# The first pass of a fused adaLN block: how h, the weight remainders and the rope parts are shared out

### What does this kernel compute?

```python
mod = (_silu(L0_c) @ L0_wmod).reshape(L0_c.shape[0], 6, 1, -1)
sa, ca, ga, sb, cb, gb = (mod[:, 0], mod[:, 1], mod[:, 2], mod[:, 3], mod[:, 4], mod[:, 5])
ga = (2 * (ga >= 0) - 1) * jnp.maximum(jnp.abs(ga), 0.25)
gb = (2 * (gb >= 0) - 1) * jnp.maximum(jnp.abs(gb), 0.25)
h = _layernorm(x, axis=-1) * (1 + ca) + sa
x = x + ga * attention(h)       # 16 heads of 16, latent k and v, rope parts from h
h = _layernorm(x, axis=-1) * (1 + cb) + sb
x = x + gb * ffn(h)             # silu(h W1') * (h W3'), Walsh-Hadamard, W2'
```

### Which lines change?

- h of sequence 0: ScalarE writes the high parts straight from PSUM, with the modulation applied; VectorE writes h_raw from PSUM and subtracts to get the remainders, which GpSimd did before. The product for the latent and the rope rows no longer waits for the remainders before its first four terms.
- GpSimd makes both the high part and the remainder of wb, where ScalarE made the high part.
- Rope: VectorE adds once, ScalarE rounds the sum to its high part.
- The gates: ScalarE moves the raw gates out of PSUM in the first pass; VectorE's four steps are done one per step in steps 0 to 3 of the second pass, and the gates are sent to DRAM there.
- Filler products, whose results nobody reads: three on the first loaded tensor ahead of the modulation, one behind the query weights, one behind every maximum tile of the first pass.

```diff
@@ -112,7 +112,7 @@
-        gate_sign, gate_row = inv[0:B, 0, :], inv[0:B, 1, :]
+        gate_in, gate_row, gate_sign = inv[0:B, 0, :], inv[0:B, 1, :], attn[0:B, 0, :]
...
@@ -199,7 +200,7 @@
             "k0": (SCB, [(h_ready, 1)]), "v0": (MISC, [(lo_done, 1)]), "q1": (SCB + 2, [(kv_lo_done, 1), (rope_mul, 2)]),
-            "k1": (PVB, [(w_hi_done, 3), (wq_lo_done, 1)]), "v1": (SCB, [(lo_done, 2)]), "maxT0": (MISC, [(v_evac, 1)]),
+            "k1": (PVB, [(w_hi_done, 2), (wq_lo_done, 1)]), "v1": (SCB, [(lo_done, 2)]), "maxT0": (MISC, [(v_evac, 1)]),
         }
@@ -396,6 +397,10 @@
                     wait(sp, attn_lo_done, DT * (k.b - 1) + 1)
+                if k.kinds == SECOND:
+                    sp.wait_ge(gate_sb, 1)
+                    sp.dma_start(gates_dram, gate_row).then_inc(gates_sent, 16)
+                    sp.wait_ge(gates_sent, 16)
                 if k.cur:
@@ -425,14 +430,11 @@
                 if k.kinds == FIRST:
-                    sp.wait_ge(gate_sb, 1)
-                    sp.dma_start(gates_dram, gate_row).then_inc(gates_sent, 16)
                     sp.wait_ge(mod_psum, 2)
                     sp.dma_start(hada[:, :], hada_in).then_inc(hada_sb, 16)
-                    sp.wait_ge(gates_sent, 16)
 
@@ -466,6 +468,13 @@
 
+            def warm_up(times):
+
+                for _ in range(times):
+                    nc.tensor.matmul(ps[:, MAXB, 0:first.shape[1]], ident, first[:, :], start=True, stop=True)
+
+            pe.wait_ge(first_in_sb, 16)
+            warm_up(3)
             pe.wait_ge(silu_c, 1)
@@ -538,9 +547,11 @@
                     wait(pe, h_hi_done, DT * (k.b + 2))
+                    pairs = [(w[:, t, :], h[:, t, :]) for w, h in terms_of((wkr_hi, wkr_lo), (h_hi, h_lo)) for t in range(DT)]
+                    product(ps[:, bank, :], pairs[0:2 * DT], len(pairs))
                     wait(pe, h_lo_done, DT * (k.b + 2))
-                    pairs = [(w[:, t, :], h[:, t, :]) for w, h in terms_of((wkr_hi, wkr_lo), (h_hi, h_lo)) for t in range(DT)]
-                    last = product(ps[:, bank, :], pairs, len(pairs))
+                    for i, (w, h) in enumerate(pairs[2 * DT:]):
+                        last = nc.tensor.matmul(ps[:, bank, :], w, h, start=False, stop=i == DT - 1)
                 elif name[0] == "q":
@@ -580,18 +591,18 @@
                         query_weights()
+                        warm_up(1)
                     if k.kinds == FIRST and s == 3:
                     if k.kinds == FIRST and s == 5:
-                        pe.wait_ge(w_hi_done, 2)
-                        pe.wait_ge(w_lo_done, 2)
+                        pe.wait_ge(wb_lo_done, 1)
                     if k.kinds == FIRST and s == 6:
                     if k.kinds == FIRST and s == 10:
-                        pe.wait_ge(gate_sb, 1)
+                        pe.wait_ge(gate_moved, 1)
                         later_modulation()
@@ -627,6 +638,10 @@
                             tile(j)
+                        if tile is max_tile and ahead and k.kinds == FIRST:
+                            bank, count = (SCB, 2) if s < 13 else (PVB, 4)
+                            wait(pe, lo_done, count)
+                            nc.tensor.matmul(ps[:, bank, :], wkr_hi[:, 0, :], h_hi[:, 0, :], start=True, stop=True)
 
@@ -685,9 +700,6 @@
             nc.scalar.copy(flat(wkr_hi[:, :, :]), wkr_raw).then_inc(w_hi_done, 1)
-            act.wait_ge(wb_in_sb, 16)
-            nc.scalar.copy(flat(wb_hi[:, :, :]), wb_raw[:, :]).then_inc(w_hi_done, 1)
-
             def modulate(i, bank, columns):
@@ -721,6 +733,8 @@
                             nc.scalar.dma_start(to.bitcast(f32), source.bitcast(f32)).then_inc(stack_loaded[0], 16)
+                        act.wait_ge(gate_psum, 1)
+                        nc.scalar.copy(gate_in, ps[0:B, SCB + 1, :]).then_inc(gate_moved, 1)
                     if k.kinds == FIRST and s == 10:
@@ -732,7 +746,7 @@
                                 copy_pv(k.b, s // TT - 1)
-                        if s in (1, 2) and j == 0:
+                        if s in (1, 2) and j == 0 and k.kinds != FIRST:
                             h_hi_part(k.b + 1, s - 1)
@@ -763,11 +777,19 @@
                     wait(act, mod_sb, 2 * (part + 1))
+                    if k.kinds == FIRST:
+                        wait(act, h_ready, n)
+                        nc.scalar.activation(h_hi[:, n, :], ps[:, bank, :], ACT.Identity,
+                                             scale=mod_t[:, 0, 2 + n:3 + n], bias=mod_t[:, 0, n:n + 1]).then_inc(h_hi_done, 1)
+                        return
                     modulate(n, bank, mod_t[:, 0 if k.ffn else k.b + 1, 4 * part:4 * part + 4])
                     nc.scalar.copy(kv[0:LAT, :], ps[0:LAT, bank, :]).then_inc(kv_hi_done, 1)
+                    if k.kinds == FIRST:
+                        act.wait_ge(rope_added, 1)
+                        nc.scalar.copy(r_hi[:, :], rope_c[0:PART, :]).then_inc(rhi_done, 1)
                 elif name[0] in "qk":
@@ -864,18 +886,19 @@
 
-            def guarded_gates():
-
-                dve.wait_ge(gate_psum, 1)
-                gate_in, gate_tmp = ps[0:B, SCB + 1, :], ps[0:B, MAXB + 2, :]
-                nc.vector.tensor_scalar(gate_tmp, gate_in, 0.0, 2.0, ALU.is_ge, ALU.mult).then_inc(gate_step, 1)
-                dve.wait_ge(gate_step, 1)
-                nc.vector.tensor_scalar(gate_sign, gate_tmp, -1.0, None, ALU.add).then_inc(gate_step, 1)
-                dve.wait_ge(gate_step, 2)
-                nc.vector.tensor_tensor(gate_tmp, gate_in, gate_sign, ALU.mult).then_inc(gate_step, 1)
-                dve.wait_ge(gate_step, 3)
-                nc.vector.scalar_tensor_tensor(out=gate_row, in0=gate_tmp, scalar=0.25, in1=gate_sign,
-                                               op0=ALU.max, op1=ALU.mult).then_inc(gate_sb, 1)
+            def guarded_gates(step):
+
+                wait(dve, gate_step, step)
+                if step == 0:
+                    dve.wait_ge(gate_moved, 1)
+                    nc.vector.tensor_scalar(gate_row, gate_in, 0.0, 2.0, ALU.is_ge, ALU.mult).then_inc(gate_step, 1)
+                elif step == 1:
+                    nc.vector.tensor_scalar(gate_sign, gate_row, -1.0, None, ALU.add).then_inc(gate_step, 1)
+                elif step == 2:
+                    nc.vector.tensor_tensor(gate_row, gate_in, gate_sign, ALU.mult).then_inc(gate_step, 1)
+                else:
+                    nc.vector.scalar_tensor_tensor(out=gate_row, in0=gate_row, scalar=0.25, in1=gate_sign,
+                                                   op0=ALU.max, op1=ALU.mult).then_inc(gate_sb, 1)
 
@@ -912,10 +935,10 @@
                     if k.kinds == FIRST and s == 3:
-                        dve.wait_ge(w_hi_done, 3)
+                        dve.wait_ge(w_hi_done, 2)
                         nc.vector.tensor_tensor(flat(wq_lo[:, :, :]), ps[:, PVB, :], flat(wq_hi[:, :, :]).bitcast(f32), ALU.subtract).then_inc(wq_lo_done, 1)
-                    if k.kinds == FIRST and s == 6:
-                        guarded_gates()
+                    if k.kinds == SECOND and s < 4:
+                        guarded_gates(s)
                     if k.kinds == FIRST and s == 10:
@@ -959,22 +982,32 @@
                 n = int(name[-1]) if name[-1].isdigit() else 0
-                if name == "kvrope":
+                if name == "hT1" and k.kinds == FIRST:
+                    dve.wait_ge(mod_sb, 2)
+                    wait(dve, misc_full, k.used(name) + 1)
+                    for i in (1, 0):
+                        wait(dve, h_hi_done, 1 - i)
+                        nc.vector.tensor_scalar(h_raw[:, i, :], ps[:, FIRST_BANKS[f"hT{i}"][0], :], mod_t[:, 0, 2 + i:3 + i], mod_t[:, 0, i:i + 1],
+                                                ALU.mult, ALU.add).then_inc(h_ready, 1)
+                    dve.wait_ge(h_ready, DT)
+                    for i in range(DT):
+                        dve.wait_ge(h_hi_done, i + 1)
+                        nc.vector.tensor_tensor(h_lo[:, i, :], h_raw[:, i, :], h_hi[:, i, :].bitcast(f32), ALU.subtract).then_inc(h_lo_done, 1)
+                elif name == "kvrope":
                     wait(dve, rlo_done, k.b + 1)
                     nc.vector.tensor_tensor(rope_s[:, :], ps[LAT + PART:P, bank, :], trig[LAT + PART:P, :], ALU.mult).then_inc(rope_mul, 1)
+                    if k.kinds == FIRST:
+                        turned = rope_c[0:PART, :]
+                        dve.wait_ge(rope_mul, 2)
+                        nc.vector.tensor_tensor(turned, turned, rope_s[:, :], ALU.add).then_inc(rope_added, 1)
                     wait(dve, kv_hi_done, k.b + 2)
                     if k.kinds == FIRST:
-                        turned = rope_c[0:PART, :]
-                        dve.wait_ge(rope_mul, 2)
-                        nc.vector.tensor_tensor(r_hi[:, :], turned, rope_s[:, :], ALU.add).then_inc(rhi_done, 1)
                         dve.wait_ge(rhi_done, 1)
```

(15 more changed lines are left out.)

### What does the profiler show before the change?

One profiled execution on the slowest core, in us unless ns is written; L12 is line 12 of the kernel. 1 busy time (PEld: TensorE's weight loads), 2 busy tenths in 40 slices (PEclk: granted clock), 3 DMA queues, 4 the chain that ended last, 5 costly groups with the idle time before them and its releaser, 6 DMA issues.

```text
span 806.4 us, 12329 instructions
## 1 busy us (share of the span) xinstructions
PE 783.2 (97%) x4228; PEld 538.8 (67%) x4228; DVE 518.0 (64%) x926; ACT 443.9 (55%) x854; POOL 385.1 (48%) x299
## 2 busy tenths in 40 slices
PE   4799999999999999999999999999999999999997
PEld 4465555555655655655655654479888898988987
DVE  2888878778788788788778775683533425343242
ACT  2256777677687677677677687652423234242331
POOL 4283656655655655755754741453241423334111
PEclk9779999999999999999999999999999999999999
DMA  6422332422322322322322324001010101101010
GB/s 187 129 69 83 89 86 84 108 67 83 107 68 90 101 67 91 100 67 69 97 67 75 90 73 166 27 22 34 7 33 0 33 0 33 33 0 33 0 33 27
DMA packets 44976, 52.99 MB, mean 66 GB/s; under 512 B 14328, under 2 KB 26424, under 8 KB 44928
## 3 DMA queue, kind: packets, MB, share of 16 engines
q1 hardware_dynamic: 43648, 51.75, 21.9%
q10 hardware_dynamic: 1280, 0.62, 0.3%
HBM read 16.39 MB, written 4.47 MB: 26 GB/s over the span
## 4 chain that ended last, share of the span: by engine, by line
PE 90%; DVE 4%; DMA 2%; POOL 1%; ACT 1%; SPq 1%; issue 1%; POOLq 0%; DVEq 0%; ACTq 0%
PE ps L500 29%; PE ps L615 17%; PE ps L607 15%; PE ps L526 15%; PE ps L675 11%; PE ps L506 2%; DVE maxima L956 1%; DMA wmod_sb<-wmod 1%; DMA w_raw<-w2t 1%; DVE rope_s L968 1%; DVE trig L967 1%; DVE kv L970 1%; DMA stack<-parts 0%; PE ps L564 0%; PE ps L560 0%
## 5 line engine op out<-in xcount | busy, mean ns | idle before, releaser
L956 DVE TENSOR_REDUCE maxima<-ps 128x1 f32<-128x512 f32 x512 | 319.6, 682 | 75.3 <-PE ps L607 75.0
L753 ACT ACTIVATE probs<-ps 128x512 f32<-128x512 f32 x512 | 272.0, 608 | 110.6 <-PE ps L615 110.5
L615 PE MATMUL ps<-stack 97*128 97x512 f32 x512 | 216.5, 427 | 1.1 <-ACT probs L753 1.1
L607 PE MATMUL ps<-stack 96*128 96x512 f32 x512 | 209.2, 416 | 3.7 <-DVE maxima L956 1.9
L615 PEld LDWEIGHTS ps<-stack 97*128 97x128 f32 x512 | 96.7, 190 | 128.3 <-ACT probs L753 76.5
L526 PE MATMUL ps<-probs,v_ones 128*32 128x512 f32 x1024 | 136.4, 605 | 0.0
L803 ACT ACTIVATE silu_sb<-ps 128x512 f32<-128x512 f32 x64 | 38.2, 597 | 162.9 <-PE ps L500 162.9
L1083 POOL CAST stack<-rope_rows 48x4096 fp32r<-48x4096 f32 (+1 forms) x32 | 113.0, 3543 | 24.0 <-DMA rope_rows<-r_hi 23.9
L607 PEld LDWEIGHTS ps<-stack 96*128 96x128 f32 x512 | 99.9, 196 | 29.5 <-DVE maxima L956 11.0
L1005 DVE TENSOR_TENSOR hid<-ps,silu_sb 128x512 f32<-128x512 f32 x64 | 44.2, 690 | 94.9 <-PE ps L500 90.1
L1060 POOL TENSOR_TENSOR h_lo<-h_raw,h_hi 128x512 fp32r<-128x512 f32 x32 | 40.8, 1287 | 88.9 <-ACT h_hi L698 88.6
(11 more groups left out here) (114 smaller groups left out, 965.7 us busy)
## 6 DMA issues: line engine op xcount, KB each, us to landing
stack<-parts SPq DMA_DIRECT2D x190, 128.0 KB, 2.8
x<-x_in SPq DMA_DIRECT2D x8, 512.0 KB, 4.4
attn<-pv_sb SPq DMA_DIRECT2D x32, 128.0 KB
inv<-inv_dram SPq DMA_DIRECT2D x16, 256.0 KB
out<-x SPq DMA_DIRECT2D x7, 512.0 KB, 3.1
gate_now<-gates_dram SPq DMA_DIRECT2D x16, 128.0 KB, 3.6
wmod_sb<-wmod SPq DMA_DIRECT2D x1, 1024.0 KB, 10.8
w_raw<-w2t SPq DMA_DIRECT2D x1, 1024.0 KB, 5.8
```

The lines of the kernel that those rows point to most:

```text
L607: nc.tensor.matmul(ps[:, MAXB + max_turn[at], :], stack[mg][0:MROW, 0, j, qt * P:(qt + 1) * P], stack[mg][0:MROW, 1, j, :], start=True, st ...
L615: nc.tensor.matmul(ps[:, SCB + sc_turn[at], :], stack[g][0:MROW + 1, 1, j, kt * P:(kt + 1) * P], stack[g][0:MROW + 1, 0, j, :], start=True ...
L753: nc.scalar.activation(probs[:, s % 2, j, :], ps[:, SCB + sc_turn[J * s + j], :], ACT.Exp, scale=SCALE).then_inc(exp_done, 1)
L956: nc.vector.tensor_reduce(out=maxima[mg % 2][:, TT * j + qt:TT * j + qt + 1], in_=ps[:, MAXB + max_turn[at], :], axis=AX.X, op=ALU.max).th ...
```

### How long did it take before?

| | before |
|---|---|
| median of 3 runs | 807.77 us |
| the profiled execution, its own time | 808.26 us |
| its span | 806.4 us |
| TensorE busy | 783.2 us (97%) |
| VectorE busy | 518.0 us (64%) |
| ScalarE busy | 443.9 us (55%) |
| GpSimd busy | 385.1 us (48%) |
| first maximum product starts | 32.44 us |
| first score product starts | 48.35 us |

### What happened to the run time?

New time over old: 0.9972, so close to no change.

The changed kernel takes 805.14 us, the median of 14 runs (803.05 to 806.21), beside 806.92 us for the kernel before, 14 runs (804.95 to 808.9). The ratio is 0.9972, with a 95% interval of 0.9961 to 0.9984: 2.3 us by the ratio, 1.8 us by the medians. The traced executions differ by more, 806.4 and 801.3 us of span, because the one of before was among its longer ones and the one of after (803.13 us) among its shortest.

What follows compares the result with a forecast made beforehand. The prediction took nearly the whole kernel as bound by TensorE, but the first pass as a serial chain. Its terms, 4.7 - 0.8 + 1.4 - 0.8 = 4.5 us gained, gave 803.3 us, range 800.0 to 806.5.

Steps and rivals of the forecast that it cites:

- The chain ahead of the first maximum: Serial steps of the first pass before the first maximum product: shortened or removed, 4.7 us saved in all.
- modulation: On the first pass's chain: 3.56 us becomes 1.95 with TensorE at speed; 1.2 of the 1.6 us counted.
- h and the product for the latent and rope rows: First pass: VectorE makes the remainders and hi parts start early, 2.0 us; the product overlaps or runs faster, 0.8 us.
- the rope part: First pass, ahead of the first maximum: one VectorE step of 0.7 us leaves the chain.
- the transfers behind it: Between the rope parts and the first maximum product: 3.88 us of transfers, only shifted, not shortened.
- The fillers behind the maximum tiles: Maximum phase: cost 0.8 us until the clock returns; second pass then starts at full clock, worth 1.4 us.
- the term for the gates: Four steps of 0.68 us each move from slack into the second pass, among VectorE's maxima: 0.8 us lost.
- The strongest way to a slower time: Clock stays 0.50 through the maximum phase: 24 tiles cost 6 us, gates 2.7; about 812 us; slower had chance 0.05.

### Why was the prediction right in place and time, and twice too large in the gain?

The forecast was 803.3 us in a range of 800.0 to 806.5, from 807.77. The median, 805.14, lies in it, and the way was right. The forecast gain of 4.5 us was twice the measured one, 1.8 to 2.3 us.

**The main cause of the gain** is that the serial chain of the first pass got shorter. With every filler product left out, and so with TensorE as slow as before, the first maximum product started 20.52 us after the modulation, and before the change 23.73: 3.2 us from the new division of work alone, of which 1.5 us are left at the end of the trace, and the kernel took 0.9981 of the time of before (0.9972 to 0.9991). The fillers are the other part. Added alone to the kernel before, they gave 0.9974 (0.9965 to 0.9983), as much as the whole change with 0.9972; in that trace 1.0 us came ahead of the first maximum product and 0.6 us behind it. So by the medians the two parts do not simply add up. In the changed kernel's three traces the fillers ahead of the modulation bring 1.5 to 2.6 us on top of the new division of work.

**The chain ahead of the first maximum was forecast at 4.7 us less.** It was 4.5 us less from the start of the modulation in the first trace of the changed kernel, and 5.2 and 5.6 in two more. By terms: modulation 1.2 forecast, 1.2 to 1.6 measured (3.56 us became 2.34, 2.09 and 1.92), of which only 0.8 reached the chain in the first trace, as the transposes behind it waited 0.4 us for VectorE's xn; h and the product for the latent and rope rows 2.8 forecast, 3.3 measured (from the start of the transposes to the end of the product 8.13 us became 4.87, the transposes' own gain included, for which the forecast had no term); the rope part 0.7 forecast, 0.6 measured (4.30 us from the product's end to the end of r_lo became 3.71). That the transfers behind it are only shifted held: 7.74 us from the end of r_lo to the first maximum before, 7.87 after. The start of the modulation itself moved by 1.2 us in that trace. That is not counted as a gain of the change: before the change the modulation starts when wmod has landed, and that moment differs from execution to execution; in the changed kernel's first two traces wmod was there earlier and the modulation starts right behind the three fillers. In the traces of all kernels here the start lay between 7.24 and 8.75 us.

**The fillers behind the maximum tiles were forecast to cost 0.8 us and give back 1.4, 0.6 net.** The clock does what was said: at half for the first six maxima, which came 0.86 us apart instead of 0.60, and full from 33 us on, where it had been at half until 51 us. The cost is not to be seen at the end of the maximum phase, as the products behind run at full clock: from the first maximum product to the first exponential 16.47 us, and 16.58 before. What they return depends on the gates. With the gates put back where they were, the stretch from the first exponential to VectorE's aggregation of the statistics in the second pass took 40.87 us instead of 41.65, 0.8 us less, and the whole stretch from the first maximum product to that aggregation 56.92 instead of 58.23, 1.3 us less; with the fillers alone added to the kernel before it was 57.61, 0.6 us less. In the changed kernel as it stands nothing is left of it (58.66 us, and 58.55 without these fillers), since VectorE is the bound there.

**The step that failed is the term for the gates**, forecast at 0.8 us lost. With the gates back in the first pass exactly as before, operands in PSUM, the kernel took 802.27 us instead of 803.57 in the same set of runs, a ratio to the kernel before of 0.9942 instead of 0.9960. In the traces the stretch from the first maximum to the aggregation fell from 58.6 to 56.9 us. So the move costs 1.3 us of the time and 1.7 us of that stretch. In the first pass the four steps lay in VectorE's slack; in the second, where the faster clock had just made VectorE the bound, each takes the slot of a maximum. The forecast saw the collision, but took part of it for slack, and it counted the steps at 0.68 us each, 2.7 in all. In the second pass, with their operands in SBUF and beside GpSimd's work, they took 3.63 us. (Back in the first pass with their operands left in SBUF, two of them took 1.61 and 3.71 us beside GpSimd's casts, and the kernel took 0.9992 of the time of before; that place is free only as long as the steps do not meet the casts.) With every filler left out and the gates in the second pass, the stretch was only 0.7 us longer than before the change (58.97 after 58.23), close to the 0.8 of the forecast. That fits a larger loss with the faster clock, by one trace of each kernel. Behind the first maximum as a whole the forecast had a loss of 0.2 us, and the three traces show 0.4 us.

**What of the gap stays open.** The gates explain 0.5 to 0.9 us of a gain that is 2.2 us short, and larger savings ahead of them make up for that in the traces: from the start of the modulation to the aggregation, the three traces of the changed kernel are 4.1, 4.9 and 5.2 us shorter than the one before, near the forecast of 4.5, and the kernel with the gates put back took 0.9942 of the time, 4.7 us less. The changed kernel's medians fell by less, 2.3 us by the ratio in the first set and 3.2 us in the second. Nine of the first fourteen runs lie between 805.0 and 806.2 us, the other five between 803.0 and 804.1, and no trace of a long one was had. So what cost the medians about 2 us is not shown. A candidate is that the early fillers fail in the long runs: three fillers were followed by a modulation of 3.55 us in the trace of the kernel before with fillers added and of 3.49 us in that of the changed kernel without the fillers behind the maximum tiles, and by 1.92 to 2.51 in five others. Without the early fillers the first maximum starts 1.5 to 2.6 us later after the modulation, and the medians of the two groups are 1.8 us apart. Leaving them out did not show in the ratio either, 0.9959 where the changed kernel had 0.9972 and 0.9960. And eight of the nine long runs have a mean granted clock of 0.996 to 0.998, as the five runs without the early fillers have (0.996 to 0.997), while four of the five short ones have 0.994 to 0.995. That fits, and it is argued and not shown. If it holds, the term for the modulation, 1.2 us, is the one that the medians lack.

The strongest way to a slower time, a clock that stays at half through the whole maximum phase, did not come: it was back after six maxima.

### What carries over to other kernels?

Where a serial head stands before a pipeline, shorten the chain in it, but ask of every piece that is moved out of the head who is the bound where it lands, and what the neighbouring engines do there. Here VectorE had room for the gates in the head and none behind it, least of all once the clock was back, and the steps themselves were 0.9 us longer there. In these traces a filler product paid where it ended half clock ahead of work that TensorE bounds, and was worth nothing where VectorE was the bound. Compare traces from a common event such as the start of the modulation, and hold them against the medians: the traces of the kernel before and of the changed one differed by 5.1 us where the medians differed by 1.8.

### What did the runs show of the hardware?

- In the trace of the kernel before, the granted clock reads 1.00 in every window up to 30 us, while the modulation takes 3.56 us at 8.71 and 1.95 us at 28.70. A stretch can run at half speed under a granted clock of 1.00, so the durations of like products are the surer sign. The Trainium skill, page "TensorE: Matmul & The Clock Gate", section "Part 1: The HAM clock gate (the "warmup" mystery)", says that an idle TensorE starts at 1.2 GHz and that how many products it runs so differs from run to run; the traces agree, with 1.92 to 3.55 us for the same modulation behind the three fillers.
- Speed won ahead can be lost again at once. In the changed kernel with the gate steps back in the first pass, on SBUF, the modulation took 2.51 us behind the fillers, and then the clock fell. The windows around the transposes (us, PE, PEld, DVE, ACT, POOL busy (x), granted clock, DMA share, GB/s):

```profile
8.70:11.30 2.60, 2.55 (x17) 2.58 (x18) 0.69 (x4) 0.00 (x0) 0.00 (x0) 0.73 1.01 299
11.30:16.10 4.80, 4.80 (x15) 3.78 (x15) 3.14 (x7) 2.06 (x3) 1.04 (x1) 0.50 0.55 193
```

- VectorE's two `tensor_scalar` steps of 8 x 512 from SBUF to SBUF took 1.61 and 3.71 us beside GpSimd's casts, each ending 0.28 us behind a cast. On PSUM, with no cast beside them, they took 0.68 to 0.69 us.
- The step with two inputs (`tensor_tensor`, 8 x 512) took 0.69 us beside a cast with one input in PSUM. With both in SBUF it took 1.31 us in the second pass, beside GpSimd's work, and 0.68 us where GpSimd was idle.
- The same load of 1,024 KB (w2) in the same place took 5.7 to 5.9 us in nine traces and 7.99 us in one, with a granted clock of 0.57 behind it.
